# First layer's queries as whole-number codes: scales on the products, queries one step ahead, VectorE normalizes

## Chip and metric

The kernel runs on the eight cores of one Trainium2 chip. Each core computes one batch element of 128 tokens with all weights, so the eight programs are the same and don't exchange anything. The metric is the device time in microseconds of the slowest core.

## What is computed

A decoder of six sublayers over x of 128 x 512 per core: self-attention with 4-bit codes as weights (the one that the change touches), cross-attention, a small mixture of experts, a narrow self-attention, a second cross-attention and a feed-forward layer. Each has a layer norm ahead and is added to x.

```python
q = hidden_states @ _dequant(q_codes, q_scales)     # w = (codes - 8) * scale, one scale per 128 rows and column
k = hidden_states @ _dequant(k_codes, k_scales)
v = hidden_states @ _dequant(v_codes, v_scales)
...
q = _rope(q)
k = _rope(k)
...
scores = jnp.einsum('bhqd,bhkd->bhqk', q, k) * scale + mask[None, None]
attn = jax.nn.softmax(scores, axis=-1)
out = jnp.einsum('bhqk,bhkd->bhqd', attn, v)
out = out.transpose(0, 2, 1, 3).reshape(b, s, NH * HD)
return out @ _dequant(o_codes, o_scales)
...
x = x + _L0_attn_ref(_layernorm(x, axis=-1), L0_attn_q_codes, L0_attn_q_scales, ...)
x = x + _L0_xattn_ref(_layernorm(x, axis=-1), ctx_4096, mask_BxSxS2_bk0, ...)
x = x + _L0_ffn_ref(_layernorm(x, axis=-1), ...)
x = x + _L1_attn_ref(_layernorm(x, axis=-1), ...)
x = x + _L1_xattn_ref(_layernorm(x, axis=-1), ctx_4096, ...)
x = x + _L1_ffn_ref(_layernorm(x, axis=-1), ...)
```

The first attention has 32 heads of 128 with 8 key and value heads; codes are int32 in memory, and a scale belongs to 128 rows of one column.

## The kernel before

Weights stream from HBM in blocks of 512 x 512 (1 MB, two DMAs of 512 KB), in the order of the list `ORDER`. A block lies in one of five raw slots (`weights_raw`); SyncE issues the load of block n when block n - 5 is out of its slot. A tile is 128 x 512, four to a block; `kt` numbers them. The order of work on every engine is written out by hand, and semaphores tie the engines together.

The first attention runs in steps of four heads, `s` = 0 to 7, and two that drain it. In the steady step TensorE projects the queries of step s (block q), then adds the outputs of step s - 2 (block o) into `y_bank`, turns the probabilities of step s - 1 within the o block (`probsT_bank`), turns the rotated queries (`turn_bank`, read back to `qT`), attends (`outT_bank`, step s - 1) and makes the scores of step s (`score_bank`, a mask product L714 and L732). Behind the scores VectorE takes the row maximum (L1249), ScalarE the four exps (L947), VectorE the reciprocal (L1254), and ScalarE multiplies by it (L980).

Weights of the other layers are split in a high part (ScalarE, L241) and a low part (VectorE L257, GpSimd L249) and multiplied in three passes (L144, L149). Code blocks of the first attention are not split: TensorE spreads the row of scales of a tile over 128 partitions with a product (L585, into one of the banks proj1 and turn1, of four banks at the start), VectorE makes (code - 8) x scale in place (L1128), and an fp32 product takes the tile (L160), which stands as two records in the trace. The rows run up to three blocks ahead of their product (`rows_until`, `BCAST_AHEAD`). Rotation is three VectorE operations out of PSUM (L1202, and L1207 twice) and an addition on GpSimd (L1501).

## Time and profile before

| | us |
|---|---|
| three runs | 418.33, 419.6, 440.82 |
| median | 419.6 |
| profiled execution, its own time | 423.96 |
| its span on the slowest core | 422.4 |
| TensorE busy | 386.2 (91%) |
| VectorE busy | 302.8 (72%) |
| ScalarE busy | 239.7 (57%) |
| GpSimd busy | 143.2 (34%) |

The span runs from the first to the last instruction of one core; the execution's own time holds 1.6 us around it. Busy time is an average over layers with different limits, so it is read by stretches. The chain of waits is the work that ended last, followed back from the end. TensorE's records overlap in the timeline, since a product is in flight while the next begins; the chain gives each the time by which it moved the end.

### The profile page before, as it was taken

Reading aid. Unit: us, or ns where it says so; the run is one execution under the profiler, and the core shown is the slowest. Engines: PE = TensorE matmul, PEld = TensorE weight load, DVE = VectorE, ACT = ScalarE, POOL = GpSimd, SP = SyncE. Lnnn points to the kernel's source line nnn. Section 1 sums busy time; section 2 is a strip of 40 time slices with the busy share of each in tenths; the row PEclk is TensorE's granted clock in tenths of the full one; section 3 lists DMA queues with packets and bytes.
Section 4 is the critical chain, followed back from the end, with each engine's and each line's share of the span. In section 5 each row is a group of like instructions: output and inputs, shape, how many; then the busy total and the mean of one; then the engine's idle time right before and its main releaser. Section 6 shows DMA issues by size and latency. Waiting matters only on the chain.

```text
span 422.4 us, 6439 instructions; the slowest of 8 cores (417.3 to 422.4 us)
## 1 busy us (share of the span) xinstructions
PE 386.2 (91%) x1695; PEld 276.7 (65%) x1695; DVE 302.8 (72%) x441; ACT 239.7 (57%) x541; POOL 143.2 (34%) x111
## 2 busy tenths in 40 slices
PE   2999999999999797999899998798899899999996
PEld 1455554555565586888687777675668667787764
DVE  2678556765473988979999999565695568776751
ACT  4013433334665676877858868347473368888530
POOL 0012111110323443435314347434810286655401
PEclk9999999999999968999999999869998999899997
DMA  7998776454788999989999999643365057870000
GB/s 200 282 275 244 213 233 211 154 196 150 223 238 234 273 310 251 313 306 253 282 304 372 306 252 286 234 150 99 102 186 164 1 175 224 248 240 12 2 0 25
DMA packets 26738, 86.82 MB, mean 206 GB/s; under 512 B 4128, under 2 KB 4896, under 8 KB 26704
## 3 DMA queue, kind: packets, MB, share of 16 engines
q1 hardware_dynamic: 26704, 86.42, 67.0%
q8 instruction: 15, 0.25, 0.2%
q14 instruction: 19, 0.16, 0.1%
HBM read 86.14 MB, written 0.26 MB: 205 GB/s over the span
## 4 chain that ended last, share of the span: by engine, by line
PE 64%; DVE 18%; issue 8%; DMA 5%; ACT 3%; DVEq 1%; SPq 0%; POOL 0%; ACTq 0%; POOLq 0%
PE proj_bank L144 10%; PE y_bank L160 7%; DVE weights_split L257 7%; PE y_bank L144 6%; PE proj_bank L149 6%; PE proj_bank L160 5%; PE score_bank L732 4%; PE y_bank L149 3%; PE turn_bank L590 3%; PE outT_bank L754 3%; DMA weights_raw<-weights_o 3%; PE probsT_bank L590 3%; DMA weights_raw<-weights_k 2%; PE proj_bank L585 2%; PE outT_bank L751 1%
## 5 line engine op out<-in xcount | busy, mean ns | idle before, releaser
L249 POOL TENSOR_TENSOR weights_split<-weights_raw,weights_split 128x512 fp32r<-128x512 f32 x82 | 120.8, 1487 | 119.7 <-ACT weights_split L241 119.5
L257 DVE TENSOR_TENSOR weights_split<-weights_raw,weights_split 128x512 fp32r<-128x512 f32 (+1 forms) x89 | 123.3, 1424 | 10.9 <-ACT weights_split L241 8.9
L241 ACT ACTIVATE weights_split<-weights_raw 128x1024 fp32r<-128x1024 f32 x114 | 115.6, 1053 | 19.7 <-PE y_bank L149 8.5
L144 PE MATMUL proj_bank<-weights_split,contextT 128*128 128x512 f32 x160 | 44.4, 416 | 2.9 <-DVE weights_split L257 2.7
L160 PE MATMUL y_bank<-weights_raw,v_step 128*128 128x512 f32 x88 | 45.2, 613 | 0.0
L144 PE MATMUL proj_bank<-weights_split,xT 128*128 128x512 f32 x144 | 39.7, 420 | 1.3 <-DVE v_all L1356 1.0
L144 PEld LDWEIGHTS proj_bank<-weights_split,contextT 128*128 128x128 f32 x160 | 30.3, 196 | 11.5 <-issue 5.5
L144 PE MATMUL y_bank<-weights_split,outT 128*128 128x512 f32 x144 | 37.4, 402 | 0.2 <-ACT outT L956 0.2
L1501 POOL TENSOR_TENSOR q_tok<-direct,crossed 128x512 f32<-128x512 f32 x9 | 11.8, 1309 | 74.5 <-DVE crossed L1207 74.1
L947 ACT ACTIVATE probs<-score_bank,neg_max 128x128 f32<-128x128 f32 x74 | 26.3, 369 | 14.6 <-DVE neg_max L1249 14.5
L160 PE MATMUL proj_bank<-weights_raw,v_step 128*128 128x512 f32 x64 | 32.6, 592 | 0.0
L144 PEld LDWEIGHTS y_bank<-weights_split,outT 128*128 128x128 f32 x144 | 27.4, 193 | 7.2 <-issue 0.8
L144 PEld LDWEIGHTS proj_bank<-weights_split,xT 128*128 128x128 f32 x144 | 27.2, 199 | 7.2 <-issue 2.2
L938 ACT ACTIVATE probsT<-probsT_bank 128x512 f32<-128x512 f32 (+1 forms) x24 | 13.8, 576 | 29.6 <-PE probsT_bank L590 29.4
L1249 DVE TENSOR_REDUCE neg_max<-score_bank 128x4 f32<-128x512 f32 (+1 forms) x19 | 12.8, 675 | 24.7 <-PE score_bank L732 23.2
L585 PE MATMUL proj_bank<-scales,row_choice 128*128 128x512 f32 x33 | 19.6, 594 | 10.3 <-DVE scales L1365 8.1
L1128 DVE SCALAR_TENSOR_TENSOR weights_raw<-weights_raw,proj_bank 128x512 f32<-128x512 int32 x33 | 22.6, 684 | 7.8 <-DMA weights_raw<-weights_q 4.0
L1128 DVE SCALAR_TENSOR_TENSOR weights_raw<-weights_raw,turn_bank 128x512 f32<-128x512 int32 x33 | 22.6, 684 | 5.7 <-PE turn_bank L585 5.5
L585 PE MATMUL turn_bank<-scales,row_choice 128*128 128x512 f32 x33 | 24.9, 753 | 0.0
L160 PEld LDWEIGHTS y_bank<-weights_raw,v_step 128*128 128x128 f32 x88 | 16.6, 196 | 11.6 <-issue 10.4
L149 PE MATMUL proj_bank<-weights_split,contextT 128*128 128x512 f32 x80 | 23.3, 415 | 0.0
L947 ACT ACTIVATE probs<-masked_scores,neg_max 128x128 f32<-128x128 f32 x32 | 12.6, 394 | 18.2 <-DVE neg_max L1249 18.2
(218 smaller groups left out, 653.6 us busy)
## 6 DMA issues: line engine op xcount, KB each, us to landing
weights_raw<-weights_q SPq DMA_DIRECT2D x50, 512.0 KB, 7.0
weights_raw<-weights_o SPq DMA_DIRECT2D x50, 512.0 KB, 6.3
weights_raw<-weights_k SPq DMA_DIRECT2D x24, 512.0 KB, 8.0
weights_raw<-weights_v SPq DMA_DIRECT2D x24, 512.0 KB, 8.0
head_mask<-in_position_bias SPq DMA_DIRECT2D x8, 256.0 KB, 7.5
weights_raw<-weights_moe_a SPq DMA_DIRECT2D x2, 512.0 KB, 6.0
weights_raw<-weights_moe_b SPq DMA_DIRECT2D x2, 512.0 KB, 8.0
weights_raw<-weights_ffn_w SPq DMA_DIRECT2D x2, 512.0 KB, 4.5
```

Of the source, the lines that this page charges most:

```text
L144: pe.matmul(out, stationary(HI, kt), moving(part, kt), start=first and kt == 0 and part == HI, stop=False, skip_group_check=True)
L149: done = pe.matmul(out, stationary(LO, kt), moving(HI, kt), start=False, stop=last and kt == KT - 1, skip_group_check=True)
L160: done = pe.matmul(out, stationary(kt), moving(kt), start=first and kt == 0, stop=last and kt == KT - 1, skip_group_check=True)
L241: act.activation(self.split_tiles(n, HI, half * h, half * (h + 1)), self.raw_tiles(n, half * h, half * (h + 1)), ACT.Copy).then_inc(self.h ...
L249: pool.tensor_tensor(self.split_tiles(n, LO, t, t + 1), self.raw_tiles(n, t, t + 1), as_f32(self.split_tiles(n, HI, t, t + 1)), ALU.subtra ...
L257: dve.tensor_tensor(self.split_tiles(n, LO, a, z), self.raw_tiles(n, a, z), as_f32(self.split_tiles(n, HI, a, z)), ALU.subtract).then_inc( ...
L585: pe.matmul(bcast_bank(r), row_choice[:, row:row + 1].broadcast_to([128, 128]), scales[:, r // SCALE_ROWS, :], start=True, stop=True).then ...
L590: last = pe.transpose(bank[:, h * 128:(h + 1) * 128], tok[:, h * 128:(h + 1) * 128], ident[:])
L732: last = pe.matmul(bank[:, h * 128:(h + 1) * 128], qT[:, h, :], keys, start=not masks, stop=True, skip_group_check=True)
L938: act.activation(probsT[:, cols_of(heads)], turned_probs(layer, s, part)[0][:, cols_of(heads)], ACT.Copy)\
L947: last = act.activation(probs_slot(layer, s)[:, h * S:(h + 1) * S], src[:, h * S:(h + 1) * S], ACT.Exp, bias=neg_max[:, slot(layer, s), h: ...
L1128: dve.scalar_tensor_tensor(raw, raw.bitcast(I32), 8.0, bcast_bank(r), ALU.subtract, ALU.mult)\
```

## The change

The query blocks from step 1 on (28 of the layer's 80 tiles) are no longer dequantized. ScalarE turns their codes into code - 8 in the high part of a split slot (exact whole numbers, no low part). TensorE multiplies them by the high and then the low part of x, each tile into a bank of its own (outT_bank and proj0 in turn). ScalarE copies the product out with the norm's factor into one of four `terms` (buffers that are free in this layer: `bias_o`, `kT_step`, `head_mask`'s third, `bias_ffn`), VectorE multiplies it there by the tile's spread scales, GpSimd adds the four. Queries of step s + 1 are projected in step s, behind the o block; rotation then reads SBUF. Row banks are two from the start, a query block's rows are spread within the block itself, and those of the next dequantized block within every other. Normalizing goes from ScalarE to VectorE (one operation). VectorE makes a low part of x at the start. The loads of `bias_o`, `bias_ffn` and `starts` move from the first layer into the loop over the second, since they are terms until then. A query block's raw slot is free as soon as it is converted. The order of blocks in memory traffic is the same as before.

```diff
+    if layer == SELFATT:
+        if s in LATE_KV:
+            blocks.append((layer, LATE_KV[s], 1))
+        if s >= STEPS:
+            blocks.append((CROSS0, "kv"[s - STEPS], 0))
+        if s >= 2:
+            blocks.append((layer, "o", s - 2))
+        if s + 1 < STEPS:
+            blocks.append((layer, "q", s + 1))
+        return blocks
...
+def integer(n):
+    return n in CODE_NUMBER and ORDER[n][1] == "q" and ORDER[n][2] > 0
+def dequantized_block(n):
+    return n in CODE_NUMBER and not integer(n)
+def scale_rows():
+    others = [n for n in CODE_BLOCKS if not integer(n)]
+    rows = [(others[0], kt) for kt in range(KT)]
+    for n in CODE_BLOCKS:
+        following = n if integer(n) else next((m for m in others if m > n), None)
+        rows += [(following, kt) for kt in range(KT)] if following is not None else []
+    return rows
...
+            to, raw = self.split_tiles(n, HI, half * h, half * (h + 1)), self.raw_tiles(n, half * h, half * (h + 1))
+            if n in CODE_NUMBER:
+                act.activation(to, raw.bitcast(I32), ACT.Identity, bias=minus_eight).then_inc(self.high_done, 1)
+            else:
+                act.activation(to, raw, ACT.Copy).then_inc(self.high_done, 1)
...
+        terms = [bias_o[:], kT_step[:].rearrange("p h k -> p (h k)"), head_mask[:, 2].rearrange("p h k -> p (h k)"), bias_ffn[:]]
...
-        def bcast_bank(r):
-            free = (proj1, turn1, outT_bank, probsT_bank) if r < early_rows else (proj1, turn1)
-            return free[r % len(free)]
-        def bcast_before(r):
-            same = [old + 1 for old in range(r) if bcast_bank(old) is bcast_bank(r)]
-            return same[-1] if same else 0
+        row_banks = (proj1, turn1)
+        tile_banks = (outT_bank, proj0)
...
+                if i >= len(row_banks):
+                    stream.wait_scaled(pe, *ROWS[i - len(row_banks)])
                 row = r % SCALE_ROWS
-                pe.matmul(bcast_bank(r), row_choice[:, row:row + 1].broadcast_to([128, 128]),
+                pe.matmul(row_banks[i % len(row_banks)], row_choice[:, row:row + 1].broadcast_to([128, 128]),
                           scales[:, r // SCALE_ROWS, :], start=True, stop=True).then_inc(bcast_done, 1)
...
+            def project_codes(task, between=nothing):
+                layer, kind, i = task
+                n = NUMBER[task]
+                for kt in range(KT):
+                    spread_row(n, kt)
+                    before = tile_before(n, kt)
+                    if before is not None:
+                        wait_tile_read(pe, *before)
+                    elif kt == 1:
+                        wait_read(pe, (SELFATT, "q", 0))
+                    if kt % 2 == 0:
+                        pe.wait_ge(stream.high_done, HIGH_BEFORE[n] + kt // 2 + 1)
+                    for part in (HI, LO):
+                        if i == 1:
+                            pe.wait_ge(xT_high if part == HI else xT_ready, kt // 2 + 1)
+                        done = pe.matmul(tile_banks[kt % 2], xT[:, part, kt, :], stream.tile(n, kt, HI),
+                                         start=part == HI, stop=part == LO)
+                    done.then_inc(used if kt == KT - 1 else tile_done, 1)
+                    if kt == 1:
+                        between()
...
+            def output_codes(s):
+                n = NUMBER[SELFATT, "o", s]
+                if s == 0:
+                    wait_read(pe, (SELFATT, "v", 1))
+                pe.wait_ge(outT_high, outs(SELFATT, s))
+                for h in range(G):
+                    if following(n) is not None:
+                        spread_row(following(n), h)
+                    stream.wait_scaled(pe, n, h)
+                    done = pe.matmul(y_bank, outT_whole[:, h * 128:(h + 1) * 128], stream.raw_tiles(n, h, h + 1),
+                                     start=s == 0 and h == 0, stop=s == STEPS - 1 and h == G - 1, skip_group_check=True)
+                done.then_inc(used, 1)
...
+            def self_attention():
+                for s in range(STEPS + 2):
+                    def turn_earlier_probs():
+                        if s >= 1:
+                            turn_probs(SELFATT, s - 1)
+                    for task in step_blocks(SELFATT, s):
+                        if task[0] == CROSS0:
+                            project(task)
+                        elif task[1] == "o":
+                            output_codes(s - 2)
+                        elif task[1] == "q":
+                            project_codes(task, turn_earlier_probs)
+                        else:
+                            project_whole(task)
+                            if task[1] == "v":
+                                turn_k((SELFATT, "k", 1))
+                    if STEPS - 1 <= s <= STEPS:
+                        turn_earlier_probs()
+                    if s == 1:
+                        pe.wait_ge(k_ready, K_TURNS[SELFATT, "k", 1])
+                    if s < STEPS:
+                        turn_q(SELFATT, s)
+                    if 1 <= s <= STEPS:
+                        attend(SELFATT, s - 1)
+                    if s < STEPS:
+                        scores(SELFATT, s)
...
+            def read_tiles(task, tiles=range(KT)):
+                n = NUMBER[task]
+                i = INTEGER_BLOCKS.index(n)
+                for kt in tiles:
+                    if kt == 0 and i > 0:
+                        act.wait_ge(summed, i)
+                    if kt < KT - 1:
+                        act.wait_ge(tile_done, (KT - 1) * i + kt + 1)
+                    else:
+                        act.wait_ge(used, n + 1)
+                    act.activation(terms[kt], tile_banks[kt % 2], ACT.Copy, scale=factor[:]).then_inc(tile_read, 1)
...
+            def self_attention():
+                for s in range(STEPS + 2):
+                    tasks_here = step_blocks(SELFATT, s)
+                    high(tasks_here[0])
+                    if s == 1:
+                        read_task((SELFATT, "v", 1))
+                        keys_back((SELFATT, "k", 1))
+                    if s + 1 < STEPS:
+                        read_tiles((SELFATT, "q", s + 1), range(KT // 2))
+                    if 1 <= s <= STEPS:
+                        probs_back(SELFATT, s - 1)
+                    if s + 1 < STEPS:
+                        read_tiles((SELFATT, "q", s + 1), range(KT // 2, KT))
+                    if s < STEPS:
+                        queries_back(SELFATT, s)
+                    if 1 <= s <= STEPS:
+                        out_high(SELFATT, s - 1)
+                    if s == STEPS:
+                        read_task((CROSS0, "k", 0))
+                    for task in tasks_here[1:]:
+                        high(task)
+                    if s < STEPS:
+                        exps(SELFATT, s)
...
+            def scale_tile(n, kt):
+                wait_tile_read(dve, n, kt)
+                dve.tensor_tensor(terms[kt], terms[kt], row_bank(n, kt), ALU.mult).then_inc(stream.dequantized, 1)
...
                 layer = SELFATT
-                tasks = step_blocks(layer, s)
-                q = tasks[0] if s < STEPS else None
-                last = (layer, "v", 0) if s == 0 else step_blocks(layer, s - 1)[-1]
-                dequantize(rows_during(tasks[0])[:2])
+                nxt = (layer, "q", s + 1) if s + 1 < STEPS else None
+                if s == 0:
+                    dequantize_block((layer, "v", 1))
+                elif s == 1:
+                    dequantize_block((layer, "o", 0))
+                    rotate((layer, "q", 1))
+                else:
+                    for kt in range(KT):
+                        if s - 1 < STEPS:
+                            dequantize(NUMBER[layer, "o", s - 1], kt)
+                        if s < STEPS and kt >= 2:
+                            rotate((layer, "q", s), kt - 2)
                 if 1 <= s <= STEPS:
-                    invert(layer, s - 1)
-                dequantize(rows_during(tasks[0])[2:])
-                if q:
-                    rotate(q)
-                dequantize(rows_during(tasks[1])[:2])
-                low(last, hold=int(s > STEPS))
-                if q:
-                    low(q)
-                dequantize(rows_during(tasks[1])[2:])
-                if tasks[1][:2] == (SELFATT, "k"):
-                    rotate(tasks[1])
-                if q:
+                    normalize(layer, s - 1)
+                if nxt:
+                    scale_tiles(nxt)
+                if s == 0:
+                    rotate_whole((layer, "k", 1))
+                if s >= 1:
+                    low(step_blocks(layer, s - 1)[-1], hold=int(s > STEPS))
+                if s < STEPS:
+                    low(step_blocks(layer, s)[0])
+                if s < STEPS:
                     row_max(layer, s)
...
+            def add_up(task):
+                layer, kind, i = task
+                n = NUMBER[task]
+                for kt in (1, 3):
+                    stream.wait_scaled(pool, n, kt)
+                    pool.tensor_tensor(terms[kt - 1], terms[kt - 1], terms[kt], ALU.add).then_inc(half_sums, 1)
+                if i > 0:
+                    pool.wait_ge(q_turned, q_turns(layer, i - 1))
+                pool.wait_ge(half_sums, 2 * SUMMED[task])
+                pool.tensor_tensor(q_tok[:], terms[0], terms[2], ALU.add).then_inc(summed, 1)
```

TensorE, a steady step of the first attention, its second half up to the scores. Before: four pairs of row and q tile, and the o block's first row, stand ahead of these.

```order
103 L160 MATMUL y_bank<-weights_raw,v_step 128x512
104 L585 MATMUL turn_bank<-scales,row_choice 128x512
105 L160 MATMUL y_bank<-weights_raw,v_step 128x512
106 L585 MATMUL proj_bank<-scales,row_choice 128x512
107 L590 MATMUL probsT_bank<-ident,probs 128x128 x4
108 L160 MATMUL y_bank<-weights_raw,v_step 128x512
109 L585 MATMUL turn_bank<-scales,row_choice 128x512
110 L160 MATMUL y_bank<-weights_raw,v_step 128x512
111 L590 MATMUL turn_bank<-ident,q_tok 128x128 x4
112 L754 MATMUL outT_bank<-probsT,v_all 128x512
113 L714 MATMUL score_bank<-causal,identR 128x512
114 L732 MATMUL score_bank<-kT_all,qT 128x128 x4
```

After: four pairs of row and o tile (L747), and the query block's first row, stand ahead of these. L712 is the product of codes, L635 a turn, L828 attend, L786 and L804 mask and scores.

```order
124 L712 MATMUL outT_bank<-weights_split,xT 128x512 x2
125 L630 MATMUL turn_bank<-scales,row_choice 128x512
126 L712 MATMUL proj_bank<-weights_split,xT 128x512 x2
127 L635 MATMUL probsT_bank<-ident,probs 128x128 x4
128 L630 MATMUL proj_bank<-scales,row_choice 128x512
129 L712 MATMUL outT_bank<-weights_split,xT 128x512 x2
130 L630 MATMUL turn_bank<-scales,row_choice 128x512
131 L712 MATMUL proj_bank<-weights_split,xT 128x512 x2
132 L635 MATMUL turn_bank<-ident,q_tok 128x128 x4
133 L828 MATMUL outT_bank<-probsT,v_all 128x512
134 L786 MATMUL score_bank<-causal,identR 128x512
135 L804 MATMUL score_bank<-kT_all,qT 128x128 x4
```

The turn of the probabilities has moved from the o block into the query block, and two rows and two tiles of the query block now stand between it and the turn of the queries.

VectorE, a steady step up to the row maximum (L1128 dequantizes). Before:

```order
62 L1128 SCALAR_TENSOR_TENSOR weights_raw<-weights_raw,proj_bank 128x512
63 L1128 SCALAR_TENSOR_TENSOR weights_raw<-weights_raw,turn_bank 128x512
64 L1254 RECIPROCAL inv_sum<-exp_sum 128x4
65 L1128 SCALAR_TENSOR_TENSOR weights_raw<-weights_raw,proj_bank 128x512
66 L1128 SCALAR_TENSOR_TENSOR weights_raw<-weights_raw,turn_bank 128x512
67 L1202 SCALAR_TENSOR_TENSOR direct<-proj_bank,factor,cos 128x512
68 L1207 SCALAR_TENSOR_TENSOR crossed<-proj_bank,factor,sin 128x4x64 x2
69 L1128 SCALAR_TENSOR_TENSOR weights_raw<-weights_raw,proj_bank 128x512
70 L1128 SCALAR_TENSOR_TENSOR weights_raw<-weights_raw,turn_bank 128x512
71 L1128 SCALAR_TENSOR_TENSOR weights_raw<-weights_raw,proj_bank 128x512
72 L1128 SCALAR_TENSOR_TENSOR weights_raw<-weights_raw,turn_bank 128x512
73 L1249 TENSOR_REDUCE neg_max<-score_bank 128x4
```

After, with one dequantization (L1254) more ahead of these (L1260 multiplies a copied product by its row, L1407 and L1418 normalize, L1353 and L1360 rotate):

```order
63 L1254 SCALAR_TENSOR_TENSOR weights_raw<-weights_raw,turn_bank 128x512
64 L1254 SCALAR_TENSOR_TENSOR weights_raw<-weights_raw,proj_bank 128x512
65 L1353 TENSOR_TENSOR direct<-q_tok,cos 128x512
66 L1254 SCALAR_TENSOR_TENSOR weights_raw<-weights_raw,turn_bank 128x512
67 L1360 TENSOR_TENSOR crossed<-q_tok,sin 128x4x64 x2
68 L1407 RECIPROCAL inv_sum<-exp_sum 128x4
69 L1418 TENSOR_TENSOR probs<-probs,inv_sum 128x512
70 L1260 TENSOR_TENSOR bias_o<-bias_o,proj_bank 128x512
71 L1260 TENSOR_TENSOR kT_step<-kT_step,turn_bank 128x512
72 L1260 TENSOR_TENSOR head_mask<-head_mask,proj_bank 128x512
73 L1260 TENSOR_TENSOR bias_ffn<-bias_ffn,turn_bank 128x512
74 L1402 TENSOR_REDUCE neg_max<-score_bank 128x4
```

Rotation stands among the dequantizations of the o block, now for queries projected a step ago; normalizing stands behind it and ahead of the four multiplications by scales.

## Rows read from the trace of the kernel before

**Rows 1.** Stretches: us, busy time of each engine, granted clock, DMA share, GB/s.

```profile
core 7: us, PE busy (x) PEld busy (x) DVE busy (x) ACT busy (x) POOL busy (x), PEclk, DMA share, GB/s
87.46:99.58 12.12, 11.84 (x44) 6.62 (x44) 7.94 (x16) 4.59 (x15) 1.27 (x1) 1.00 0.57 172
99.58:110.23 10.65, 10.65 (x40) 5.96 (x40) 5.05 (x9) 5.68 (x17) 1.46 (x2) 1.00 0.58 186
...
160.00:164.00 4.00, 1.72 (x11) 1.04 (x9) 3.79 (x7) 1.14 (x3) 0.00 (x0) 1.00 0.94 312
164.00:168.00 4.00, 3.79 (x18) 3.73 (x19) 2.48 (x3) 4.00 (x6) 2.26 (x2) 0.57 1.00 222
```

**Rows 2.** Chain of waits in the first attention: start us, us, what.

```profile
37.47 0.24 PE proj_bank L585
...
49.74 0.23 PE proj_bank L585
...
87.69 0.86 PE proj_bank L160 x2
...
97.15 0.44 PE turn_bank L590 x4
97.59 0.86 PE outT_bank L754 x2
98.45 0.23 PE score_bank L714
98.69 0.89 PE score_bank L732 x8
99.58 0.23 PE proj_bank L585
...
120.89 0.25 PE proj_bank L585
...
129.73 1.87 PE proj_bank L144 x8
...
136.33 0.71 DVE x_stream L1141 x2
```

**Rows 3.** Timeline of GpSimd: start us, us, line, operation, [idle before <- releaser].

```profile
93.69 1.27 POOL L1501 TENSOR_TENSOR q_tok<-direct,crossed 128x512 f32<-128x512 f32 x1 [10.84 <-DVE crossed L1207]
...
143.12 1.29 POOL L249 TENSOR_TENSOR weights_split<-weights_raw,weights_split 128x512 fp32r<-128x512 f32 x1
```

**Rows 4.** Timeline of VectorE.

```profile
92.69 0.87 DVE L1207 SCALAR_TENSOR_TENSOR crossed<-proj_bank,factor,sin 128x256 f32<-128x256 f32 x2
93.47 0.68 DVE L1128 SCALAR_TENSOR_TENSOR weights_raw<-weights_raw,proj_bank 128x512 f32<-128x512 int32 x1
94.06 0.68 DVE L1128 SCALAR_TENSOR_TENSOR weights_raw<-weights_raw,turn_bank 128x512 f32<-128x512 int32 x1
...
99.68 0.69 DVE L1249 TENSOR_REDUCE neg_max<-score_bank 128x4 f32<-128x512 f32 x1 [2.59 <-PE score_bank L732]
...
143.25 1.70 DVE L1191 SCALAR_TENSOR_TENSOR x_stream<-centered,rstd,x_stream 128x512 f32<-128x512 f32 x1 [0.25 <-POOL rstd L1512]
...
161.30 0.16 DVE L1254 RECIPROCAL inv_sum<-exp_sum 128x4 f32<-128x4 f32 x1
161.57 0.23 DVE L1257 TENSOR_SCALAR inv_sum<-inv_sum,row_any 128x4 f32<-128x4 f32 x1
161.90 0.69 DVE L1265 TENSOR_TENSOR probs<-probs,inv_sum 128x512 f32<-128x512 f32 x1
```

**Rows 5.** ScalarE: timeline, and one group by form from 62 to 121 us.

```profile
97.69 0.60 ACT L974 ACTIVATE qT<-turn_bank 128x512 f32<-128x512 f32 x1 [1.79 <-PE turn_bank L590]
...
101.77 0.21 ACT L947 ACTIVATION_READ_ACCUMULATOR probs<-score_bank,neg_max 128x1 f32 x1
...
L241 ACT ACTIVATE weights_split<-weights_raw 128x1024 fp32r<-128x1024 f32 x4 | 4.2, 1056 | 0.0
```

**Rows 6.** DMA issued from 25 to 27 us: SyncE's queue, and time to landing.

```profile
25.47 0.99 SPq L228 DMA_DIRECT2D weights_raw<-weights_q  x2
...
weights_raw<-weights_q SPq DMA_DIRECT2D x2, 512.0 KB, 7.7
```

261 lines of the change are left out of this document (137 added, 124 removed).

## The prediction

> **What bounds the kernel now.** I read the busy time by stretches first, then the chain of waits, then the timelines of VectorE, ScalarE and GpSimd inside one step. The change works in the first attention layer alone, from about 8 us to 136.3 us, where y is added to x [rows 2]. In a full step there (87.46 to 99.58 us) TensorE is busy 11.84 of 12.12 us, while VectorE is busy 7.94, ScalarE 4.59 and DMA moves at 0.57 of its engines' time [rows 1]. In the next step TensorE is busy all of 10.65 us [rows 1]; that step has four scale rows fewer. So TensorE sets the pace, and a step is the sum of its products. From the chain [rows 2]: a spread row 0.23, an fp32 tile 0.86, four turns 0.44, attend 0.86, the mask 0.23, scores 0.89. Eight rows and eight tiles with two turns, attend, mask and scores give 8 x 1.09 + 0.88 + 1.98 = 11.6, and about 0.5 is waiting; without four of the rows it is 10.65. The marks that I compare with are the ends of scores: 37.47 (step 0), 49.74 (1), 110.23 (6), 120.89 (7), then 129.73 and 136.33 for the two steps that drain the layer [rows 1, 2].
>
> **What the change saves.** Seven query blocks, 28 tiles, go from an fp32 product of 0.86 to two products of weights that need no low part. Eight such products in the next layer take 1.87, so two take 0.47 [rows 2]. 28 x 0.39 = 10.9 us less on TensorE. The number of spread rows stays at 80, so nothing is gained there; before, they ran three blocks ahead and the last steps had few, while now each query block spreads its own. A full step of TensorE's work is then 11.6 - 1.56 = 10.0.
>
> **What it adds, step by step.** Four things are new in the loop: ScalarE converts the codes and copies each product out of PSUM; VectorE multiplies the copies by their rows; GpSimd adds them (three additions and one as before); VectorE normalizes. There are now two banks for rows, and the third row of a query block waits until VectorE has scaled its first tile. I lay out one steady step (2 to 6), T = 0 at the end of scores.
>
> VectorE: row maximum 0.10 to 0.79 [rows 4]. It dequantizes the o block of the next step as its rows come, one per 1.09: the last one starts at 3.7, since the rotation's direct half (0.69) goes before it. The crossed half ends at 5.15 (0.87 for both parts [rows 4]). The exps are over at 2.4 (101.98 - 99.58) [rows 2, 5] and don't hold this. The reciprocal is issued 0.08 before crossed ends, and what depends on it starts 0.27 after it started [rows 4], so normalizing could begin at 5.35 and end by 6.0.
>
> GpSimd starts adding the rotated halves 0.13 after the crossed half ended (92.69 + 0.87 to 93.69) [rows 3, 4], at 5.3: just ahead. A VectorE operation that reads two SBUF operands at such a time waited: at 143.25 it took 1.70 beside a GpSimd operation that began at 143.12, and ended 0.54 after that one, where 0.69 is usual [rows 3, 4]. A dequantization beside GpSimd's addition at 93.69 kept its 0.68 [rows 3, 4]; it reads one operand from PSUM. So normalizing ends at 5.3 + 1.27 + 0.54 = 7.1, and the scaling of tiles, with a PSUM operand, goes on unhindered.
>
> The Trainium skill (SBUF — State Buffer, section "SBUF: two separate sides") says that a VectorE instruction with two SBUF inputs and a GpSimd one take a shared port pair by an exclusive lock, that whichever starts first keeps it, and that the loser fully blocks. The trace agrees in the place just read. Were bandwidth shared instead, normalizing would end near 6.6 and a step would be half a microsecond shorter; if VectorE came first it would end at 6.0.
>
> TensorE: the o block 4.36 (four rows, four tiles), then row, tile, row, tile of the query block: 5.76. The turn of the probabilities waits for 7.1 and the signal: 7.25. This is 1.5 us of new idle time where there were 0.3 before. After a wait an instruction takes some 0.2 longer, so the turn ends at 7.9. The third row needs the first scaled tile (normalizing, then 0.69: 7.7, signal 7.86): no further wait. Row, tile, row, tile: 9.3. Turn of q 9.7, attend 10.6, mask 10.8; ScalarE copied the fourth tile at 10.0 and gives q back at 10.5 (0.60 each [rows 5]); scores end at **11.7**. Before, steps 2 to 6 took 60.5 us (49.74 to 110.23); five of 11.7 are 58.5: **-2.0**.
>
> Start: VectorE now makes the low part of x (two operations) before it dequantizes anything, and there are two row banks, not four; but TensorE waits for its cold and dense opening anyway, so I cost this at +0.2 and offset it by two rows fewer: the v block ends near 25.2. Then q of head group 0 (29.5), turn of k (30.0), k1 (34.3), two tiles of q1 (35.7). ScalarE is in the middle of converting block q2, which stands ahead of the copies in its order: its load is issued at 25.5 and takes 7.7 to land [rows 6], so 33.6 for the second half, and the conversion of 1.06 [rows 5] ends at 34.7. The copy of q1's first tile ends at 35.7, its scaling at 36.5, the third row goes at 36.6: 0.9 of waiting. Rest of q1 38.3, turn of q 38.7, copies 2 and 3 ahead of q's own on ScalarE, q ready at 39.6, scores end at 40.8 where 37.47 stands now: **+3.3**. In this time one more query block was projected, whose work is missing at the end, not here.
> Step 1 (v1, turn of k1, q2): as a steady step with 0.44 more: 12.2 against 12.27: **-0.1**.
> Step 6 to 7: VectorE subtracts the low part of the next layer's k block behind the scaled tiles now and not before scores, in conflict with GpSimd's adds; row maximum comes some 1.2 late. Step 7 has only an o block ahead of the turn (4.4) and the turn waits for normalizing until 7.8: it ends at 11.3 against 10.66: **+0.65**.
> Step 8: o7's rows stand in this step and not earlier, so normalizing ends near 8.0 behind four dequantizations; the turn comes after o6, not inside it, and attend waits for the copy: 10.25 against 8.84: **+1.4**. Step 9 as before, 6.6.
> Sum: 3.3 - 0.1 - 2.0 + 0.65 + 1.4 = **+3.3 us**. This is the same as 10.9 saved and about 2.5 of old waits gone against some 16 to 17 of new ones.
>
> Edits that I cost at nothing: bias rows loaded later (0.5 MB among loads that leave gaps at 121 to 129 us; at worst 1 to 2 us), the conversion itself (14 x 1.06 on an engine that was busy 4.6 of 12 [rows 1, 5]; if a query block landed over 11 us after its issue, ScalarE would hold the copies), query slots freed earlier. Two opposite effects I leave to the range: the long idle stretch in step 7 may lower the clock (+1.5: after 2.3 us idle in 160 to 164 the next 4 us had 0.57 [rows 1]), and the next layer's first loads wait less (-1 to -2).
>
> The profiled execution took 423.96 us, above the median of 419.6; the sum is a difference, so on the median it gives 419.6 + 3.3 = **423 us**.
>
> **The rivals.** (a) VectorE gets to the probabilities first, or the port conflict is mild: the margin is under 0.1 us. A steady step is then 10.6, and six steps give 6.6 back: 416.5. For it: so small a margin. Against: both delays repeat to the hundredth.
> (b) Slower: GpSimd's sums come late. The sum of the four tiles is ready at T + 1.95 of the next step (fourth scaling -0.9, then two additions of 1.27), and rotation wants it at 3.1. If VectorE's two-operand operations block GpSimd more, or copies slip, by over 1.2 us, rotation, normalizing, scaling and the third row all slip, and the loop runs PE, ACT, DVE, POOL in series: about 1.2 more in each of six steps, 430. For it: the chain has four engines in it. Against: 1.15 us of slack.
> (c) The clock falls in each step's gap, not only in step 7: with half of a step's 10 us of products at 1.2 GHz instead of 2.4 each step would lose 5 us, 435 or more in all. A gap of 2.3 did it, mine are 1.5.
> (d) The waits don't form, because some order that I read as serial overlaps: the 10.9 alone give 409. Against: the third row cannot go before the scaled tile, and that not before normalizing, by the order of VectorE.
>
> **How the numbers follow.** Chances: forecast 0.53, (a) 0.24, (b) 0.12, (c) 0.05, (d) 0.06. The forecast case spans 419 to 427 by its two open effects and the start; (a) reaches to 414, (b) from 426 up. The range 414 to 430 leaves out (d), (c) and a third of (b): under 0.2. Two per cent is 8.4 us, about what a measurement here can tell from no change: below 411.2 lie (d) and a bit of (a), 0.07; above 428.0 lie (c) and most of (b), 0.13; the rest 0.80.
>
> **What would show it.** In the profile after: the two-pass products at 0.47 a tile; steady steps of 11.7 between ends of scores; TensorE's longest wait in the layer on the probabilities' turn, 1.5 a step, released by VectorE's normalizing, whose mean is near 1.7 and not 0.7; scores of step 0 near 40.8; ScalarE's conversion waiting for no load but the first two; y complete near 139.6. I am wrong if normalizing takes 0.7 (then a), if rotation waits for GpSimd (then b), or if the wait for row spreading is larger than the wait for the probabilities.

## The result: 4% slower

The changed kernel took 437.64 us (436.58 to 446.32, 4 runs), the kernel before on the same chip 419.38: a ratio of 1.0395, interval 1.0328 to 1.0462. (Ratios and intervals in this document compare fast runs alone; in a slow one, such as 446.32 here and 440.82 before, the cores of a die run longer at a lower granted clock.) The forecast was 423, range 414 to 430. The profiled execution took 438.49 us with a span of 436.7 on its slowest core; its busy times on the page are:

```profile
PE 380.6 (87%) x1695; PEld 280.4 (64%) x1695; DVE 304.6 (70%) x451; ACT 264.5 (61%) x553; POOL 176.6 (40%) x133
```

TensorE is busy 5.6 us less than before and the span is 14.3 longer, so the loss is idle time. The stretches of the slowest core, where [rows 1] stood before (a steady step, the step with the small vector work behind it, step 7, the drain, and the clock in step 7; PEclk is the share of TensorE's full clock that was granted, 1.00 for 2.4 GHz):

```profile
core 1: us, PE busy (x) PEld busy (x) DVE busy (x) ACT busy (x) POOL busy (x), PEclk, DMA share, GB/s
67.01:79.13 12.12, 10.68 (x44) 6.76 (x44) 8.95 (x14) 8.53 (x18) 5.13 (x5) 1.00 0.63 199
79.13:92.48 13.35, 10.82 (x44) 6.71 (x44) 10.59 (x15) 8.01 (x17) 5.09 (x5) 1.00 0.51 155
117.57:130.98 13.41, 9.18 (x32) 5.16 (x31) 10.93 (x13) 6.21 (x14) 7.06 (x5) 0.87 0.62 166
130.98:148.30 17.32, 15.52 (x55) 9.36 (x54) 7.52 (x11) 8.39 (x17) 4.00 (x3) 1.00 0.67 212
124.00:132.00 8.00, 5.54 (x24) 4.06 (x25) 5.29 (x5) 2.39 (x4) 2.94 (x2) 0.79 0.87 189
```

What TensorE waited for from 12 to 148.3 us (total, times, longest):

```profile
PE probsT_bank L635 <- DVE probs L1418: 12.5, 8, 2.8
PE proj_bank L630 <- DVE weights_raw L1254: 5.3, 5, 2.1
PE proj_bank L630 <- DVE bias_o L1260: 1.3, 1, 1.3
PE outT_bank L828 <- ACT probsT L1038: 1.2, 2, 0.8
PE proj_bank L630 <- DVE crossed L1342: 0.8, 1, 0.8
```

The first line is the wait that the prediction named. It is not alone: L630 spreads rows, and waits for the operation that read the row two before it (the 0.8 in the last line is another wait, for a product's bank, which stands ahead of a row). In the steady step the chain of waits runs from VectorE to TensorE; the piece that answers to [rows 2]:

```profile
67.01 0.29 PE proj_bank L630
...
71.47 0.67 DVE crossed L1360 x2
72.14 0.10 DVE inv_sum L1407
...
72.33 1.78 DVE probs L1418
74.11 0.14 issue
74.25 0.63 PE probsT_bank L635 x4
74.87 0.44 PE proj_bank L630
75.31 0.56 PE outT_bank L712 x2
...
76.99 1.01 PE outT_bank L828 x2
```

GpSimd's timeline has the three adds that matter, against [rows 3]:

```profile
72.28 1.27 POOL L1673 TENSOR_TENSOR q_tok<-direct,crossed 128x512 f32<-128x512 f32 x1 [3.34 <-DVE crossed L1360]
...
79.76 1.27 POOL L1668 TENSOR_TENSOR q_tok<-bias_o,head_mask 128x512 f32<-128x512 f32 x1
...
93.12 1.27 POOL L1668 TENSOR_TENSOR q_tok<-bias_o,head_mask 128x512 f32<-128x512 f32 x1
```

and VectorE's the operations that each of them held, against [rows 4]:

```profile
72.33 1.77 DVE L1418 TENSOR_TENSOR probs<-probs,inv_sum 128x512 f32<-128x512 f32 x1
...
79.96 1.62 DVE L1524 TENSOR_TENSOR scales<-head_mask,scales 64x512 fp32r<-64x512 f32 x1
...
93.20 1.27 DVE L1542 TENSOR_SCALAR pad_add<-mask_bytes 128x128 fp32r<-128x128 uint8 x1
...
116.58 2.90 DVE L287 TENSOR_TENSOR weights_split<-weights_raw,weights_split 128x512 fp32r<-128x512 f32 x2
119.40 0.68 DVE L1402 TENSOR_REDUCE neg_max<-score_bank 128x4 f32<-128x512 f32 x1
```

GpSimd begins 0.05 us ahead of the normalizing, as forecast, and normalizing ends 0.55 after it. The same happens twice where the prediction had not looked, and before the row maximum of step 7 the low part of the next layer's block takes 2.90.

To see where the time went over the layer I took, for each of the eight cores, the starts of the scores and of y's addition, and compare the medians (of the times in the first and last row, of each core's own difference in the others):

| stretch | before | after | difference | forecast |
|---|---|---|---|---|
| scores of step 0 start | 37.57 | 40.17 | +2.6 | +3.3 |
| step 1 | 12.28 | 13.57 | +1.3 | -0.1 |
| steps 2 to 6 | 59.9 | 62.6 | +2.7 | -2.0 |
| step 7 | 10.65 | 13.27 | +2.6 | +0.65 |
| step 7's scores to y's addition | 16.3 | 18.4 | +2.1 | +1.4 |
| y's addition | 136.8 | 148.2 | +11.4 | +3.3 |

Steps 2 to 6 apart: 12.05, 12.12, 13.36, 13.05, 12.04. The medians of the later additions to x move by 11.1, 10.4, 10.9, 13.9 and 13.9 us. The step of 2.9 is the work of two cores: cores 0 and 1 took 84.2 us for the fifth sublayer, at a lower granted clock, the other six 76.4, and in the kernel before all cores took 77.6 to 78.9. From y's addition to the end of its work the median core took 281.4 us, before 282.0.

The granted clock also differs between the cores inside the first layer, which matters for the last two stretches of the table. In step 7 it was 0.83 to 0.91 on seven cores (13.2 to 13.7 us) and 1.00 on core 4 (12.15). In the drain it was 0.87 to 0.89 on cores 2, 5 and 7 (20.2 to 20.7 us) and 0.98 to 1.00 on the others (18.1 to 18.5). Before, it was 1.00 in step 7 and at least 0.97 in the drain.

### The profile page after: what moved, and what is told of

Read it like the earlier page. It is cut to its first block, busy times and chain, and to the rows that moved or that the text cites. A ratio compares the mean times of both kernels' runs of the same rounds, so it can differ in the third digit from the quotient of the medians.

```text
span 436.7 us, 6605 instructions; the slowest of 8 cores (425.3 to 436.7 us)
## 1 busy us (share of the span) xinstructions
PE 380.6 (87%) x1695; PEld 280.4 (64%) x1695; DVE 304.6 (70%) x451; ACT 264.5 (61%) x553; POOL 176.6 (40%) x133
## 4 chain that ended last, share of the span: by engine, by line
PE 60%; DVE 19%; issue 9%; ACT 5%; DMA 4%; DVEq 1%; SPq 0%; ACTq 0%; POOL 0%; POOLq 0%
PE proj_bank L169 11%; PE y_bank L169 7%; PE proj_bank L174 6%; PE score_bank L804 4%; DVE probs L1418 4%; PE y_bank L174 4%; PE outT_bank L828 4%; PE turn_bank L635 3%; DVE weights_split L287 3%; PE probsT_bank L635 3%; PE y_bank L747 3%; PE proj_bank L630 3%; DMA weights_raw<-weights_q 2%; DVE weights_raw L1254 2%; ACT weights_split L272 2%
## 5 line engine op out<-in xcount | busy, mean ns | idle before, releaser
L279 POOL TENSOR_TENSOR weights_split<-weights_raw,weights_split 128x512 fp32r<-128x512 f32 x82 | 126.7, 1561 | 114.4 <-ACT weights_split L272 114.2
L272 ACT ACTIVATE weights_split<-weights_raw 128x1024 fp32r<-128x1024 f32 x114 | 115.5, 1053 | 24.8 <-PE y_bank L174 10.4
L287 DVE TENSOR_TENSOR weights_split<-weights_raw,weights_split 128x512 fp32r<-128x512 f32 (+1 forms) x89 | 112.3, 1300 | 12.4 <-ACT weights_split L272 10.5
L169 PE MATMUL proj_bank<-weights_split,contextT 128*128 128x512 f32 x160 | 42.4, 407 | 0.3 <-DVE v_step L1499 0.3
L630 PE MATMUL proj_bank<-scales,row_choice 128*128 128x512 f32 x40 | 24.5, 612 | 16.0 <-DVE scales L1524 8.6
L1047 ACT ACTIVATE probs<-score_bank,neg_max 128x128 f32<-128x128 f32 x74 | 26.2, 366 | 20.2 <-DVE neg_max L1402 20.1
L635 PE MATMUL probsT_bank<-ident,probs 128*128 128x128 f32 x104 | 17.2, 290 | 17.4 <-DVE probs L1418 17.0
L747 PE MATMUL y_bank<-weights_raw,v_step 128*128 128x512 f32 x64 | 32.2, 592 | 0.0
L635 PEld LDWEIGHTS probsT_bank<-ident,probs 128*128 128x128 f32 x104 | 12.6, 147 | 26.2 <-issue 24.5
L1418 DVE TENSOR_TENSOR probs<-probs,inv_sum 128x512 f32<-128x512 f32 (+1 forms) x26 | 26.2, 1006 | 2.7
L630 PE MATMUL turn_bank<-scales,row_choice 128*128 128x512 f32 x40 | 26.6, 666 | 0.0
L270 ACT ACTIVATE weights_split<-weights_raw,minus_eight 128x1024 fp32r<-128x1024 int32 x14 | 15.6, 1154 | 14.9 <-DMA weights_raw<-weights_q 14.7
L630 PEld LDWEIGHTS proj_bank<-scales,row_choice 128*128 128x128 f32 x40 | 7.8, 195 | 26.1 <-issue 26.0
L1254 DVE SCALAR_TENSOR_TENSOR weights_raw<-weights_raw,proj_bank 128x512 f32<-128x512 int32 x26 | 17.8, 684 | 8.1 <-PE proj_bank L630 7.5
## 6 DMA issues: line engine op xcount, KB each, us to landing
weights_raw<-weights_moe_b SPq DMA_DIRECT2D x2, 512.0 KB, 12.3
```

Of the source, the lines that this page charges most:

```text
L169: pe.matmul(out, stationary(HI, kt), moving(part, kt), start=first and kt == 0 and part == HI, stop=False, skip_group_check=True)
L272: act.activation(to, raw, ACT.Copy).then_inc(self.high_done, 1)
L279: pool.tensor_tensor(self.split_tiles(n, LO, t, t + 1), self.raw_tiles(n, t, t + 1), as_f32(self.split_tiles(n, HI, t, t + 1)), ALU.subtra ...
L287: dve.tensor_tensor(self.split_tiles(n, LO, a, z), self.raw_tiles(n, a, z), as_f32(self.split_tiles(n, HI, a, z)), ALU.subtract).then_inc( ...
L630: pe.matmul(row_banks[i % len(row_banks)], row_choice[:, row:row + 1].broadcast_to([128, 128]), scales[:, r // SCALE_ROWS, :], start=True, ...
L635: last = pe.transpose(bank[:, h * 128:(h + 1) * 128], tok[:, h * 128:(h + 1) * 128], ident[:])
```

## The experiments

Every ratio is against runs of the kernel before on the same chip. As the scores of step 0 start earlier or later with the loads from one profiled execution to the next, I give the layer as two numbers, medians of the cores: the start of these scores, and the time from there to y's addition. For the kernel before they are 37.57 and 99.3, for the changed one 40.17 and 108.0.

**GpSimd waits.** The lock or something else?

```diff
                     elif task[:2] == (SELFATT, "o") and s < STEPS:
+                        pool.wait_ge(probs_ready, at_wide(SELFATT, s - 1))
                         add_rotated((SELFATT, "q", s), q_tok)
```

> The changed kernel, but GpSimd adds the rotated halves only when VectorE has normalized (one wait more on GpSimd, nothing else). Theory 1, the lock: normalizing takes 1.78 us instead of 0.69 because GpSimd's addition starts 0.07 us ahead of it; here it takes 0.7, TensorE's wait for the turn of the probabilities falls from 1.44 to some 0.35, a steady step goes from 12.04 to 10.9 to 11.2, and with seven steps the time falls by 6 to 8 us, to about 430. Theory 2, the serial loop: the wait only moves to the third scale row (product, copy on ScalarE, scaling, row), the steady step stays at 11.8 or more and the time within 2 us of 437.6.

433.2 us, ratio 1.0188 (1.0119 to 1.0257). Steady steps fell from 12.05 to 11.10 and 11.18, the layer from 108.0 to 101.2. VectorE's timeline:

```profile
73.05 0.17 DVE L1407 RECIPROCAL inv_sum<-exp_sum 128x4 f32<-128x4 f32 x1
73.32 0.69 DVE L1418 TENSOR_TENSOR probs<-probs,inv_sum 128x512 f32<-128x512 f32 x1
```

and GpSimd's:

```profile
74.21 1.29 POOL L1673 TENSOR_TENSOR q_tok<-direct,crossed 128x512 f32<-128x512 f32 x1 [4.30 <-DVE probs L1418]
```

Only the order changed, no work. The collision costs 0.95 us a step; step 1 fell by 1.0, too. Steps 4, 5 and 7 (12.41, 12.12, 13.08) kept their surplus, so that is something else.

**Normalizing on VectorE in the kernel before**, between its second and third dequantization.

```diff
                 if 1 <= s <= STEPS:
-                    invert(layer, s - 1)
+                    normalize(layer, s - 1)
                 dequantize(rows_during(tasks[0])[2:])
```

> The kernel before with one part of the change: VectorE normalizes in the first attention, at the place where it computed the reciprocal (between the second and the third dequantization), and ScalarE doesn't. No addition of GpSimd stands near that place. Theory 1: normalizing takes 0.69 there and costs next to nothing, since VectorE was busy 8 of 12 us: 419 to 421. If VectorE as such had no room for it (theory 2, VectorE late everywhere), each step would grow by 0.6 and the time go to 424 or more.

425.9 us, ratio 1.0004 (0.9964 to 1.0045). It costs nothing as such. One row of it settles another question: there GpSimd is idle beside `pad_add`, and the operation takes

```profile
91.78 0.22 DVE L1380 TENSOR_SCALAR pad_add<-mask_bytes 128x128 fp32r<-128x128 uint8 x1
```

where the changed kernel took 1.27 for the same work beside GpSimd's add.

**Normalizing back on ScalarE in the changed kernel.**

```diff
+                    if 1 <= s <= STEPS:
+                        act.wait_ge(inverted, inversions(SELFATT, s - 1))
+                        for h in range(G):
+                            head = probs[:, (s - 1) % 2, h * S:(h + 1) * S]
+                            last = act.activation(head, head, ACT.Copy, scale=inv_sum[:, (s - 1) % 2, h:h + 1])
+                        last.then_inc(probs_ready, 1)
                     high(tasks_here[0])
```

> The changed kernel with one part undone: ScalarE normalizes again, ahead of its conversion of codes, and VectorE computes the reciprocal behind the second dequantization. Theory 1: the turn of the probabilities no longer waits, but ScalarE's copies of the first tiles come some 1.2 us later (1.3 for normalizing), so the third row waits instead; a steady step is 11.1 to 11.4, the time 431 to 433. Theory 2 (order and number of engines in the loop, not the lock): 436 to 439, as changed.

435.75 us, ratio 1.0234 (1.0175 to 1.0294), layer 103.3. Step 7 fell to 11.13; its clock was 1.00 on seven of the cores, so the fair comparison is with the 12.15 of the changed kernel's core 4, and 1.0 of the fall comes with the edit. But the steady step stayed at 11.9 and my expectation missed. TensorE's waits say why:

```profile
PE proj_bank L630 <- DVE bias_o L1266: 9.7, 7, 1.7
PE proj_bank L630 <- DVE weights_raw L1260: 5.4, 5, 2.1
```

The turn is free and the third row waits instead. ScalarE's timeline shows what stands ahead of the copies now:

```profile
70.77 1.28 ACT L1107 ACTIVATE probs<-probs,inv_sum 128x128 f32<-128x128 f32 x4
71.93 2.19 ACT L270 ACTIVATE weights_split<-weights_raw,minus_eight 128x1024 fp32r<-128x1024 int32 x2
74.02 0.68 ACT L1098 ACTIVATE bias_o<-outT_bank,factor 128x512 f32<-128x512 f32 x1
```

The copy of the first tile starts 6.2 us after the scores end (67.8), where the changed kernel has 5.2, since the conversion (2.19 a block) stands behind the normalizing. So the conversion is covered only as long as ScalarE doesn't normalize.

**The small operations of steps 4, 5 and 7 elsewhere.** `scales_low(1)` and the mask's operations go between the dequantizations of the step after, and the next layer's low part from step 6 to step 7.

```diff
+                        if kt == 1 and s == 4:
+                            scales_low(1)
+                        if kt == 1 and s == 5:
+                            dve.wait_ge(tables_loaded, 16 * len(tables))
...
-                if s < STEPS:
+                if s < STEPS and s != 6:
                     low(step_blocks(layer, s)[0])
```

> The changed kernel with three jobs of VectorE moved away from GpSimd's last addition of each step: the low part of the second scales and the mask constants go between the dequantizations of the following step, the low part of the next layer's key block from step 6 into step 7. By the changed kernel's trace steps 4, 5 and 7 take 13.37, 13.03 and 13.64 against 12.04 of the others. Theory 1: steps 4 and 5 fall to 12.1 to 12.3 and step 7 to about 12, together 3 to 4 us: 434. If it were DMA or the clock that made these steps long, nothing changes.

438.49 us, ratio 1.0306 (1.0235 to 1.0377). Steps 2 to 7: 12.04, 12.12, 12.38, 12.03, 12.03, 12.02: the surpluses of steps 4 and 5 are gone, but for 0.3 in step 4, where `scales_low(1)` now stands, and step 7 is 1.25 shorter, at about the same clock (0.86 to 0.93). The layer is 105.8. y's addition came no earlier (148.8), because in this execution the scores of step 0 started at 43.05, 2.9 later than in the changed kernel's. That is where I learned to read the two apart.

**Both edits together** (the wait of the first, the moves of the fourth).

> Both edits together: GpSimd waits until VectorE has normalized, and the three jobs of VectorE are moved away from GpSimd's last addition. If the two losses are separate and both come from the lock, they add: steady steps 11.1 as in the first experiment, steps 4, 5 and 7 also 11.1 to 11.4, ratio to the kernel before 1.0188 - 0.0089 = about 1.010. If the second loss only shows while the loop is tight in its first form, the ratio stays near 1.015 or above.

428.37 us, ratio 1.0126 (1.0061 to 1.0191). Steps 12.58, 11.09, 11.17, 11.30, 11.10, 11.10, 10.51; layer 99.0, as in the kernel before. Step 7 came in two kinds: 10.5 on five cores, at a clock of 1.00, and 11.95 on three. The drain took 19.7 as a median instead of 16.3, and here too the clock has a part: 18.2 on core 0, where it was 0.99, and 19.4 to 19.7 on the other seven (0.91 to 0.93). On one of the three TensorE's timeline has

```profile
117.03 1.09 PE L635 MATMUL turn_bank<-ident,q_tok 128*128 128x128 f32 x4 [1.09 <-POOL q_tok L1673]
117.91 1.92 PE L828 MATMUL outT_bank<-probsT,v_all 128*128 128x512 f32 x2
```

where 0.60 and 1.10 are usual: the same work at a lower clock, and a price of 1.45 us for it.

**Normalizing earlier**, as in the second experiment, in the changed kernel: no collision is possible and VectorE's chain is shorter.

```diff
+                        if kt == 1 and s <= STEPS:
+                            normalize(layer, s - 1)
                         if s < STEPS and kt >= 2:
                             rotate((layer, "q", s), kt - 2)
-                if 1 <= s <= STEPS:
-                    normalize(layer, s - 1)
```

> The changed kernel with one piece of VectorE's order moved: reciprocal and normalizing stand between the second and the third dequantization of the o block (where the kernel before had the reciprocal), ahead of the rotation instead of behind it. GpSimd adds nothing at that time. Theory 1 (lock and place): normalizing takes 0.69, the turn of the probabilities waits for nothing, the third row of scales waits some 0.8 for the first scaled tile, a steady step is 10.8 to 10.9, ratio 1.016 to 1.019 as in the first experiment or 0.003 better. Theory 2 (VectorE has too much before the scaling in any order): step 11.5 or more, ratio over 1.025.

435.01 us, ratio 1.025 (1.0182 to 1.0319); steps of 11.6, not 10.9. Normalizing took 0.69 and nobody waited for the turn, but TensorE's timeline has a pause at most rows of the query block:

```profile
73.99 0.47 PE L630 MATMUL turn_bank<-scales,row_choice 128*128 128x512 f32 x1 [0.26 <-DVE weights_raw L1254]
...
74.76 0.60 PE L635 MATMUL probsT_bank<-ident,probs 128*128 128x128 f32 x4
75.52 0.47 PE L630 MATMUL proj_bank<-scales,row_choice 128*128 128x512 f32 x1 [0.16 <-DVE bias_o L1260]
```

With two row banks, each row waits for VectorE to have used the row two before; VectorE's queue now delays the dequantizations. (That is read from the waits; no version had more banks.) The gain of 1.4 on the turn became three waits of 0.2, and a slower start after each.

**The same with the small operations moved.**

> The early normalizing together with the three jobs moved: every step from 2 to 7 at 10.8 to 11.2 us, the end of the first attention at the time of the kernel before or 1 us later, ratio 1.000 to 1.010. If something outside the first attention is slower too (its end moved by 11.4 us in the changed kernel, the whole by 14 to 18), the ratio stays 0.005 above what the end of the first attention says.

430.85 us, ratio 1.0174 (1.0132 to 1.0216), layer 101.3. Steps of 11.6 again, so the small operations don't set them. The waits point to the two row banks, as above.

**The drain, with a block moved.** Output block 6 goes ahead of the next layer's k block, in the work and in the loads, on top of the last version.

```diff
+        if s > STEPS:
+            blocks.append((CROSS0, "v", 0))
         if s >= 2:
             blocks.append((layer, "o", s - 2))
+        if s == STEPS:
+            blocks.append((CROSS0, "k", 0))
```

> As the early normalizing with the three jobs moved, and in step 8 the o block stands ahead of the next layer's key block, with the turn of the last probabilities within the key block. In the changed kernel the stretch from the last scores to the addition of y takes 18.4 us against 16.3 before; TensorE waits there for four late dequantizations and the turn. Expected: 16.5 to 17.3, so 1 to 2 us less than without this edit (ratio lower by 0.003 to 0.005); if the stretch is held by the arrival of the next layer's weights, no change.

438.98 us, ratio 1.035 (1.0291 to 1.0408): worse. The drain gained 0.4 only (16.6 after 17.0), and the next layer took 142.7 us instead of 137.6. In the chain of waits after y's addition stands one load:

```profile
144.19 13.75 DMA weights_raw<-weights_k
```

Blocks load in the order of the work, into the slot that the block five before left. Exchanging two blocks moved when slots come free, and the next layer began without its weights: in the version before, the same chain has a load of 7.84 us and goes on at 151.3, here at 157.9.

**The drain, with every block in its place.** On top of the version with both edits, the last output block's rows are spread inside the next layer's k block, as the kernel before does. With them, in step 8 alone, normalizing goes between VectorE's second and third dequantization, and the probabilities turn within output block 6.

```diff
+                    if part == HI and task == (CROSS0, "k", 0):
+                        spread_row(NUMBER[SELFATT, "o", STEPS - 1], kt)
...
+                    if h == 2:
+                        between()
-                    if following(n) is not None:
+                    if following(n) is not None and s != STEPS - 2:
                         spread_row(following(n), h)
```

> The version with GpSimd waiting and the three tails moved (1.0126 of the kernel before), with one thing more: in step 8 the four rows of the last output block are spread inside the next layer's k block, ahead of its products, and no longer inside the output block before; VectorE normalizes between its second and third dequantization there, and the probabilities turn after the second tile of output block 6. Every block keeps its place. In the version before this, TensorE stood idle for 0.97 and 0.84 us around the turn, and the time from the start of the scores of step 7 to y's addition was 19.7 against 16.3 before. If the drain is long because these rows come late, the two waits go and the turn's restart with them: 17.4 to 17.9, y's addition at 136.5 to 137.0, and the time about 2 us less, 1.007 to 1.009. Rival: the drain is long for another reason (the copy of the attended values, the second block of the next layer, loads): 19 or more. Rival for the whole: the next layer gives the gain back, as in the version with a block moved, where it lasted 142.7 instead of 138: then y's addition is early and the ratio stays above 1.012.

Drain 16.87 against 19.7 as medians. Part of this is the clock. Where it was at least 0.99 in both, on core 0, the drain took 16.2 against 18.2, and 16.2 is what the kernel before needs: these 2.0 are the late rows and what waits for them. (Core 4, which had 1.00 in step 7 too, took 17.2, with a wait of 1.10 for a row's bank.) TensorE's timeline in the version before this edit:

```profile
130.60 0.63 PE L635 MATMUL probsT_bank<-ident,probs 128*128 128x128 f32 x4 [0.97 <-DVE probs L1418]
132.07 1.10 PE L828 MATMUL outT_bank<-probsT,v_all 128*128 128x512 f32 x2 [0.84 <-ACT probsT L1038]
```

and with it, where both waits are gone:

```profile
129.42 0.60 PE L635 MATMUL probsT_bank<-ident,probs 128*128 128x128 f32 x4
...
131.58 1.02 PE L832 MATMUL outT_bank<-probsT,v_all 128*128 128x512 f32 x2
```

The layer takes 96.4, 2.9 less than in the kernel before. The time doesn't show it: 428.81 us, ratio 1.0173 (1.0096 to 1.025), not to be told from 1.0126. The kernel before spread widely in this batch (418.89 to 452.67, median 426.28), and the ratio rests on three of its eleven runs. Two more things stand against the gain. The scores of step 0 started at 42.14, and on four cores the granted clock was lower in the next layer, as in core 3's row:

```profile
136.00:272.00 136.00, 127.32 (x585) 107.52 (x584) 115.58 (x146) 98.19 (x171) 59.91 (x38) 0.83 0.95 276
```

(stretch, busy times, granted clock last but two; four cores had 0.82 or 0.83, the others 0.95 or 0.96). That is not a property of this order: the kernel before with later row loads (the last experiment below), profiled in the same batch, had 0.83 to 0.85 there on four cores too. For the start, ScalarE's timeline of the same core shows the copies of q1's tiles standing behind the conversion of block q2, which waits for its load:

```profile
35.08 2.44 ACT L270 ACTIVATE weights_split<-weights_raw,minus_eight 128x1024 fp32r<-128x1024 int32 x2 [3.93 <-DMA weights_raw<-weights_q]
37.42 0.67 ACT L1102 ACTIVATE bias_o<-outT_bank,factor 128x512 f32<-128x512 f32 x1
```

**Copies ahead of that conversion.** In step 0 alone, on top of the last version.

```diff
                     tasks_here = step_blocks(SELFATT, s)
-                    high(tasks_here[0])
+                    if s > 0:
+                        high(tasks_here[0])
```

> The version of the ninth experiment (GpSimd waits, small operations moved, rows of the last output block ahead) with one change on ScalarE: in step 0 the conversion of query block 2 is done behind the copies of q1's tiles and not ahead of them. In all versions of the changed kernel the scores of step 0 began between 39.8 and 43.05 us (mean of nine medians 41.2), against 37.3 to 38.3 with the queries as before, and from the start of these scores to y's addition the ninth experiment needed 96.4 us where the kernel before needs 99.2. If the late start is ScalarE waiting for the load of block 2 (it waited 0.7 to 4.4 us on the eight cores, with the copies behind it), the scores of step 0 start at 38.4 to 39.2 and near the same on all cores, y's addition is at 134.8 to 135.6, some 1.5 us ahead of the kernel before, and the ratio 0.997 to 1.006. Rival: the start is late because one more query block is projected in step 0 (4.4 us of TensorE) and its third row waits for a scaled tile in any case: 40 or later, and no gain. Second rival: the conversion, now later, holds the exps of step 0 or the tiles of step 1: step 1 then takes 14 or more instead of 12.6.

429.3 us, ratio 1.0055 (1.0033 to 1.0077), the best of all. Start 39.73, layer 97.3. The start missed the 38.4 to 39.2 that I expected. ScalarE copies at once, but TensorE still waits:

```profile
36.59 0.47 PE L630 MATMUL proj_bank<-scales,row_choice 128*128 128x512 f32 x1 [1.11 <-DVE bias_o L1265]
```

That is the copy and the scaling of the first tile, 0.69 each, which the third row needs. The wait is now 1.09 to 1.11 on all eight cores, where the ninth experiment had 1.1 to 3.2. So the rival holds for most of the start, the load for about 1 us of it. In this batch both ran at a low mean clock, the kernel before at 0.91 to 0.96 and this version at 0.90 to 0.92.

**The same edit alone in the changed kernel.**

> The changed kernel with that one edit alone (in step 0 the conversion of query block 2 behind the copies of q1's tiles). Scores of step 0 at 38.4 to 39.2 instead of 40.2, the layer else as in the changed kernel: steps 13.4, 12.0, 12.1, 13.4, 13.0, 12.0, 13.3, y's addition at 146.2 to 147.2; time 1 to 3 us less than the changed kernel, ratio 1.025 to 1.035. By the rival (the start is the added block's work) nothing changes.

437.87 us, ratio 1.0264 (1.0228 to 1.0299). Start 40.53, layer 108.6: neither is better than in the changed kernel, so alone it does nothing that its profile shows. The ratio is lower because the kernel before took 427.2 there: with a layer as long as the changed kernel's, this version loses 10.7 us in this batch and not 18.3.

**The kernel before with the three broadcast rows loaded later.**

```diff
+                if s == 1:
+                    for to, name in rows:
+                        sp.dma_start(to[:], a[name].partition_broadcast(128)).then_inc(rows_loaded, 16)
```

> The kernel before with one edit of the change alone: the loads of the three broadcast rows (0.5 MB) move from the first layer into the second step of the next layer's loop. I costed it at nothing, at worst 1 to 2 us. Theory: within 0.3% of the kernel before (0.997 to 1.003), the next layer's length unchanged at about 134. Rival: the changed kernel lost 2 to 4 us outside the first layer, and these loads, which now stand among the next layer's weights where DMA is busy 0.9 of its time, are the cause: then 1.004 to 1.008, and the next layer 1.5 to 3 us longer.

427.03 us beside 426.28 for the kernel before (8 and 11 runs, from 424.01 to 438.52 and from 418.89 to 452.67; too uneven for an interval). The difference of medians is 0.75, under what these runs can tell; an effect of 2 us isn't excluded.

## Why the prediction was wrong

**Right.** The mechanism: the first experiment removes exactly the collision and gets back 0.95 a step. In the steady step dequantization, crossed half, normalizing's start and end, and the turn stand at 3.77, 5.13, 5.32, 7.10 and 7.24 after the end of scores, where I had 3.7, 5.15, 5.35, 7.1 and 7.25. A two-pass tile is 0.46 to 0.47. By the Trainium skill (SBUF — State Buffer, section "SBUF: two separate sides") the loser of the shared ports blocks fully; the 1.77 beside an add of 1.27, and the 0.69 without, agree. Rival (a) fell: normalizing took 1.76 to 1.78 in steps 1 to 7 on all eight cores. Rival (b) did not come either: rotation never waited for GpSimd in the steady step.

**Wrong: the steady step of 11.7.** It was 12.05. The missing 0.35 lies behind TensorE's pause: I had the turn end at 7.9 and then row, tile, row, tile in 1.4; the chain has 0.44 and 0.56 for the first pair where 0.23 and 0.47 are usual, and attend took 1.01, not 0.86. I charged 0.2 once for a restart and nothing for these. They are not all restarts. Attend writes the bank that held the third tile, and it began 0.26 after ScalarE had copied that tile out:

```profile
75.96 0.69 ACT L1098 ACTIVATE head_mask<-outT_bank,factor 128x512 f32<-128x512 f32 x1 [0.40 <-PE outT_bank L712]
...
76.91 1.10 PE L828 MATMUL outT_bank<-probsT,v_all 128*128 128x512 f32 x2
```

In the first experiment, with a pause of 0.36 and not 1.44, attend takes the same 1.10 and starts 0.25 after the copy; in the seventh, where the copy was over 0.65 before, it takes 1.02. So the length of the pause does not set it; a short wait on the copy fits. The row behind the turn began 0.14 after VectorE had scaled the first tile (74.02 + 0.68), the usual distance of a wait on VectorE, so the "no further wait" of the prediction was tight. How the 0.35 divides isn't shown. Five steps: 1.75.

**Wrong: a surplus in steps 4 and 5 (1.3 and 1.0), costed at nothing.** Behind the row maximum of steps 3 and 4 VectorE has small operations that before had a quiet GpSimd beside them. GpSimd's last sum of tiles now falls at just that time. I laid out one step and multiplied by five; the two steps that are not like it I had not laid out. The fourth experiment takes both away, but for 0.3. It moves the operations, so it ends the collision and empties their place in the queue at once; the rows (1.27 against 0.22) show that they collide, and no run separates the two shares. That an operation with one input (`pad_add`, 1.27 against 0.22) can be held as well, I had not reckoned with; the Trainium skill (SBUF — State Buffer, section "Who interferes with whom") counts tensor_scalar among the operations that can take the shared pair, and these two rows agree.

**Wrong: step 1, +1.3 instead of -0.1.** VectorE rotates k1 ahead of the row maximum of step 0, out of the bank that the v block's products need next, and TensorE waits for that ahead of the block's first row: 0.8 at 42.26, and the rest of VectorE's work is later by as much. I costed step 1 "as a steady step with 0.44 more" and left out what VectorE carries over from step 0. The steady step's own 0.35 comes on top; about 0.25 is left without a place.

**Wrong: step 7, +2.6 instead of +0.65.** I had named the low part of the next layer's block behind the scaled tiles and charged 1.2 for it. It took 2.90 and stood ahead of the row maximum, which began 1.83 after the scores ended (119.40 against 117.57), where a steady step has 0.10. TensorE waited 1.00 for a row's bank and 2.82 for the turn. The rest is the clock, which I had left to the range as an open effect. Core 4 had the same waits and kept 1.00 from 124 to 132 us, where core 1 has 0.79:

```profile
124.00:132.00 8.00, 4.78 (x26) 3.30 (x25) 6.67 (x9) 3.75 (x7) 2.94 (x2) 1.00 0.53 143
```

Its turn and attend, and then core 1's attend:

```profile
127.42 0.63 PE L635 MATMUL probsT_bank<-ident,probs 128*128 128x128 f32 x4 [2.82 <-DVE probs L1418]
...
128.88 1.10 PE L828 MATMUL outT_bank<-probsT,v_all 128*128 128x512 f32 x2 [0.40 <-ACT probsT L1038]
```

```profile
127.52 2.05 PE L828 MATMUL outT_bank<-probsT,v_all 128*128 128x512 f32 x2 [0.40 <-ACT probsT L1038]
```

From the turn to the next layer's first product core 4 took 3.44 us and core 1 4.93: the clock costs 1.5, of which 1.1 lie in step 7 as the table counts it (12.15 against 13.27). The three cores of the fifth experiment at a lower clock show the same price, 1.45. At a clock of 1.00 step 7 took 12.15 in the changed kernel, 11.74 with GpSimd waiting, and 10.5 with the low part moved as well, against 10.65 before. So of the 2.6, 1.5 are collision and late row maximum and 1.1 the clock.

**Wrong: the drain, +2.1 instead of +1.4.** At a clock of 0.98 to 1.00 it was 18.1 to 18.5 against 16.2 to 16.6: the rows of the last output block with the two waits, 0.97 and 0.84, which the ninth experiment takes away. The remaining 0.2 or so of the median is the lower clock on three cores. **The start** is the one term that roughly held: +2.6 in the changed kernel, and +3.5 as a mean over the nine versions of it whose step 0 was left alone (39.8 to 43.05, mean 41.2, against 37.3 to 38.3 with queries as before), where I had +3.3, with the wait of the third row and the conversion of q2 as its parts.

In sum: 1.75 + 2.3 + 1.4 + 1.95 + 0.7 - 0.7 is 7.4 us of miss, and 0.6 more because the core of the old profile had steps 2 to 6 in 60.5 where the median core has 59.9. With the 3.3 forecast that gives the 11.4 measured at y's addition. Rival (c) was right only at the end of the layer: in the changed kernel the clock stood at 1.00 on all cores through the steady steps with their pauses of 1.44, and fell in step 7 on seven cores and in the drain on three.

**Open.** The medians of the times differ by 18.3 us, y's addition by 11.4. The profiled executions differ by 14.5 (438.49 against 423.96), since that of the kernel before was 4.6 above its median. On their slowest cores y is 11.9 late (148.27 against 136.33) and the rest of the program adds 2.3. Core 1 alone lost 6.0 in the fifth sublayer (84.2 against 78.2), where it and core 0 had a lower clock:

```profile
352.00:416.00 64.00, 63.34 (x283) 51.45 (x282) 39.22 (x50) 45.48 (x100) 31.25 (x24) 0.81 0.47 142
```

(columns as in the stretches above; the other six cores of the same execution had 1.00, core 1 before had 0.96). It explains this execution and not the median: two other runs took 436.58 and 436.79 with a mean clock of 0.96 to 0.99 on these two cores, against 0.935 here. What is left is the comparison itself: the changed kernel and the two versions that add y as late as it (148.8 and 149.1) took 437.6 to 438.5 in three batches, while the kernel before took 419.4, 425.0 and 427.2 beside them. Against the last two the loss is 13.5 and 10.7 us, near the 12.0 and 12.3 by which y is late. Whether a lower clock in later layers comes more often with the changed kernel's order isn't shown: the kernel before had it too (mean clock 0.91 to 0.96 in the last batch). Why the clock falls on some cores and not on others with the same waits isn't shown either. The loads of the three rows are bounded only loosely.

No version beat the kernel before. The best has a layer 2.0 us shorter from the first scores on and starts it 2.2 later, which nearly cancel, and is 0.55% slower.

## What to carry to other kernels

A step laid out to the hundredth is worth only as much as the steps that are not like it: lay out the first, the last, and each one with an extra operation, and ask of every such operation what now runs beside it on the engine that shares its ports. Compare stretches of two runs at the same granted clock: here a drain of 19.7 us was one of 18.2 where the clock had not fallen. Work saved on the bounding engine pays only as far as no chain through the other engines is longer; here products worth 10.9 us went, and TensorE's idle time from 12 us to y's addition grew from 2.9 to 20.5. Where two engines collided by a margin of 0.05 us, one wait on the engine with slack gave back 0.95 us a step; it is a cheap thing to try first.

## What the runs showed of the hardware

- An operation of 0.22 us on 128 x 128 bytes took 1.27 beside a GpSimd add that began 0.08 before it; a two-input one on 64 partitions took 1.62.
- An attend product that writes a bank which ScalarE had copied out 0.25 us before took 1.10, after pauses of 0.36 and of 1.44 us alike, and 1.02 where the copy was long done.
- In step 7, after pauses of 1.00 and 2.82 us, the granted clock was 0.79 on average from 124 to 132 us on core 1, between its levels of 1.2 and 2.4 GHz, and 1.00 on core 4 after the same pauses. The difference was 1.5 us.
- In a later stretch of 64 us cores 0 and 1 had 0.81 and the other six 1.00. In the ninth and the eleventh experiment four and eight cores ran the next layer (136 to 272 us) at 0.80 to 0.83, with TensorE busy 126 to 128 of these 136 us. The kernel before had 0.91 to 0.96 in its profile, from an earlier batch, with 123 to 126 us busy, and with its row loads moved 0.83 to 0.85 on four cores.
- Exchanging two blocks in the order of loads lengthened the next layer by 5.1 us (142.7 against 137.6), through one DMA of 13.75 us where the median of this stretch was 8.3.
